# First batch's loads moved ahead of A, A loaded in two halves, values projected in the other PSUM half, and a new order of the first quarter

**Trace summary.** The page is one execution under the profiler, slowest core; times in us unless marked ns, Lnnn a source line. Parts: engine busy times, 40 slices in busy tenths (PEclk is TensorE's granted clock), DMA queues, the critical chain, the costliest instruction groups (busy, mean ns, idle before and its releaser), DMA issues.

```text
span 245.1 us, 8399 instructions; the slowest of 8 cores (241.7 to 245.1 us)
## 1 busy us (share of the span) xinstructions
PE 214.1 (87%) x3757; PEld 144.8 (59%) x3757; DVE 143.5 (59%) x284; ACT 125.1 (51%) x195; POOL 80.8 (33%) x108
## 2 busy tenths in 40 slices
PE   5595797999996978999997999899999999897852
PEld 5354685744475777678655786347687765533420
DVE  0664761450009973229964615816798877697984
ACT  2066141717663913693457654588692622756430
POOL 1000697101101252112273133234622446355315
PEclk9999999999999995999999999999999999999999
DMA  7899982999570003009400000000000100110104
GB/s 164 265 285 300 350 271 52 156 150 151 155 202 12 3 5 87 3 0 281 195 4 3 5 3 0 3 0 3 3 5 4 48 7 3 48 45 0 43 0 171
DMA packets 9299, 21.35 MB, mean 87 GB/s; under 512 B 672, under 2 KB 4896, under 8 KB 8624
## 3 DMA queue, kind: packets, MB, share of 16 engines
q1 hardware_dynamic: 8832, 17.68, 23.8%
q0 software_dynamic: 432, 3.15, 8.6%
HBM read 21.87 MB, written 2.10 MB: 98 GB/s over the span
## 4 chain that ended last, share of the span: by engine, by line
PE 61%; DMA 10%; DVE 8%; POOL 7%; issue 6%; SPq 5%; ACT 3%; DVEq 0%; POOLq 0%; ACTq 0%
PE half_a L918 10%; PE half_a L935 7%; PE half_b L971 7%; DMA agk<-in_AwT 6%; PE half_b L992 6%; SPq L300 5%; POOL colsum L395 5%; DMA ctx_in<-in_ctx 4%; PE half_a L831 4%; PE half_b L831 4%; PE half_a L971 3%; PE half_b L1023 3%; PE half_b L935 3%; PE half_a L992 2%; PE half_a L876 2%
## 5 line engine op out<-in xcount | busy, mean ns | idle before, releaser
L971 PEld LDWEIGHTS half_b<-k_pad,q_exp 64*64 64x64 f32 x768 | 23.4, 135 | 4.7 <-issue 4.7
L426 POOL TENSOR_TENSOR probs<-probs,p_rs 128x512 f32<-128x512 f32 x12 | 12.5, 1048 | 40.9 <-DVE p_rs L1412 40.9
L971 PE MATMUL half_b<-k_pad,q_exp 64*64 64x32 f32 x768 | 24.8, 220 | 0.0
L992 PE MATMUL half_b<-pT,v_exp 32*32 32x32 f32 x1536 | 17.6, 195 | 5.1 <-issue 3.8
L992 PEld LDWEIGHTS half_b<-pT,v_exp 32*32 32x32 f32 x1536 | 15.4, 106 | 8.4 <-issue 7.5
L406 POOL TENSOR_SCALAR ve<-ssq 128x1 f32<-128x1 f32 x14 | 3.1, 219 | 47.8 <-ACT passed L571 47.6
L918 PE MATMUL half_a<-agk,norm_own 128*128 128x288 f32 x64 | 18.2, 438 | 0.0
L1290 DVE TENSOR_REDUCE k_nmax<-ctx_in 128x1 f32<-128x1024 f32 x4 | 4.9, 1217 | 22.4 <-DMA ctx_in<-in_ctx 22.4
L641 ACT ACTIVATE q_exp<-half_b,q_bias,q_scale 128x512 f32<-128x512 f32 x24 | 16.4, 791 | 2.9 <-PE half_b L831 2.9
L571 ACT ACTIVATE passed<-rows_x,nm 128x1024 f32<-128x1024 f32 x14 | 16.1, 1148 | 0.4
L918 PEld LDWEIGHTS half_a<-agk,norm_own 128*128 128x128 f32 x64 | 13.0, 208 | 4.2 <-issue 1.0
(11 more groups left out here) (240 smaller groups left out, 482.5 us busy)
## 6 DMA issues: line engine op xcount, KB each, us to landing
row_const<-in_rows SPq DMA_DIRECT2D x1, 2304.0 KB, 12.9
ctx_in<-in_ctx SPq DMA_DIRECT2D x4, 512.0 KB, 6.9
rows_x<-in_x SPq DMA_DIRECT2D x4, 512.0 KB, 14.0
agk<-in_AwT SPq DMA_DIRECT2D x1, 2048.0 KB, 14.4
bw<-in_BwT SPq DMA_DIRECT2D x1, 2048.0 KB, 22.2
out<-rows_x SPq DMA_DIRECT2D x8, 256.0 KB, 2.1
ctxT_own<-in_ctxT SPq DMA_DIRECT2D x3, 512.0 KB, 10.6
norm_own<-in_xT SPq DMA_DIRECT2D x3, 512.0 KB, 7.5
```

Of the source, the lines that this page charges most:

```text
L426: G.tensor_tensor(w, w, scale.unsqueeze(2).broadcast_to([P, TPB, 2 * HD]), ALU.mult).then_inc(w_done, 1)
L971: mm = nc.tensor.matmul(ps[c, i * 2 * HD:(i + 1) * 2 * HD], q_exp[b][c, t, :], k_pad[b % 2][c, t * HD:(t + 2) * HD], start=False, stop=(i ...
L992: mm = nc.tensor.matmul(ps[c, i * 2 * HD:(i + 1) * 2 * HD], v_exp[b][c, t, :], pT[b][c, t, :], start=True, stop=True)
```

**Old kernel.**

- time, median of 2 runs: 246.65 us (245.78 to 247.51)
- profiled execution: 246.86 us; its span 245.1 us on the slowest core
- cores' spans: 241.7 to 245.1 us
- busy: PE, DVE, ACT, POOL: 87%, 59%, 51%, 33%

**Task.**

```python
x = x + tanh(g_xattn[0]) * L0_xattn(layernorm(x), ctx, ctx)
x = x + tanh(g_ffn[0]) * L0_ffn(layernorm(x), A_w, B_w, Wq_w, keys)
x = x + tanh(g_xattn[1]) * L1_xattn(layernorm(x), ctx, Wq, bq, Wk, bk, Wv, bv, Wo, bo)
x = x + tanh(g_ffn[1]) * L1_ffn(layernorm(x), quantized gate / up / down weights)

# L0_xattn: linear attention over 8 heads of 16 channels
qh = softmax(q, over a head's channels); kh = softmax(k, over the 1024 positions)
kvs = einsum('bnhd,bnhe->bhde', kh, vh); out = einsum('bnhd,bhde->bnhe', qh, kvs)
# L0_ffn: 64 experts of rank 8, the best 16 by a router
scores = (x @ Wq_w.T) @ keys.T; gate = softmax over the 16 best, 0 elsewhere
out = ((x @ A_w.T) * gate of its expert) @ B_w.T * 2
# L1_xattn: q from x, k and v from ctx (1x1 projections), each position attends to a window of 16
# L1_ffn: int8-quantized rows, silu(gate) * up, clipped to +-10, quantized again, down projection
```

**Modification.** The loads of batch 0 (context, transposed context, x, transposed x) go out before A. A is loaded in two halves of four chunks, each with its own semaphore. Batch 0's values are projected into banks 2 and 3 of `half_a` in place of banks 1 and 2 of `half_b`, so they no longer wait for the copied keys; batch 0's key projection is split around `spread_max(0)`; batch 1's key projection now waits for the copied values. The lists of TensorE, VectorE, ScalarE and GpSimd are reordered, among them: batch 0's whole first layer ahead of batch 1's, `project_v(1)` right behind `rank_up(0, 7)`, and GpSimd's issue of the three feed-forward weight loads behind `weights(0, 0)`.

```diff
@@ -212,7 +212,7 @@
         ps_a = [half_b, half_a, half_a, half_a]
         ps_bc = [half_b, half_b, half_b, half_a]
         all_banks = [True, False, False, True]
-        v_bank = [1, 2, 2, 2]
+        v_half, v_bank = half_a, 2
         ffn_bank = [2, 2, 0, 2]
 
         def bank_of(b, g):
@@ -245,7 +245,7 @@
 
 
         const_in = sem("const_in"); gates_in = sem("gates_in"); bf_in = sem("bf_in"); router_in = sem("router_in")
-        aw_in = sem("aw_in"); bw_in = sem("bw_in"); rows_in = sem("rows_in"); weights_in = sem("weights_in")
+        aw_in = [sem(f"aw_in{i}") for i in range(2)]; bw_in = sem("bw_in"); rows_in = sem("rows_in"); weights_in = sem("weights_in")
         x_in = [sem(f"x_in{i}") for i in range(B)]
         xT_in = [sem(f"xT_in{i}") for i in range(B)]
         ctx_loaded = [sem(f"ctx_loaded{i}") for i in range(B)]
@@ -253,7 +253,7 @@
         tanh_done = sem("tanh_done"); scaled = sem("scaled"); zeroed = sem("zeroed"); filled = sem("filled")
         gk_mm = sem("gk_mm"); gk_done = sem("gk_done")
         kmax_done = sem("kmax_done"); kdiag_done = sem("kdiag_done"); kmax_mm = sem("kmax_mm"); shift_done = sem("shift_done")
-        ek_done = sem("ek_done"); krs_done = sem("krs_done"); kvs_mm = sem("kvs_mm"); kvs_done = sem("kvs_done")
+        ek_done = sem("ek_done"); kvs_mm = sem("kvs_mm"); kvs_done = sem("kvs_done")
         stat = sem("stat"); agg = sem("agg"); rows_var = sem("rows_var")
         sum_done = [sem(f"sum_done{i}") for i in range(4)]; mean_done = [sem(f"mean_done{i}") for i in range(4)]
         sq_done = [sem(f"sq_done{i}") for i in range(4)]
@@ -261,7 +261,7 @@
         nb_done = {i: sem(f"nb_done{i}") for i in (2, 3)}; nb0_done = [sem(f"nb0_done{i}") for i in range(B)]; gate_scaled = sem("gate_scaled")
         eq_done = sem("eq_done")
         colsum_done = sem("colsum_done"); colsum_mm = sem("colsum_mm"); colsum_in = sem("colsum_in")
-        out0_mm = sem("out0_mm"); rden_done = sem("rden_done"); o0_done = sem("o0_done"); x1T_done = sem("x1T_done"); x1_mm = sem("x1_mm")
+        out0_mm = sem("out0_mm"); inverse_done = sem("inverse_done"); o0_done = sem("o0_done"); x1T_done = sem("x1T_done"); x1_mm = sem("x1_mm")
         z_mm = sem("z_mm"); sc_done = sem("sc_done"); top_done = sem("top_done"); route = sem("route")
         exp_route = sem("exp_route"); rest_route = sem("rest_route"); gate_sum = sem("gate_sum"); gate_rs = sem("gate_rs"); gate_done = sem("gate_done")
         zc_done = sem("zc_done"); zg_done = sem("zg_done"); zT_mm = sem("zT_mm"); zT_done = sem("zT_done"); out1_mm = sem("out1_mm")
@@ -299,6 +299,10 @@
             def load(dst, src, done):
                 sp.dma_start(dst, src).then_inc(done, 16)
 
+            def load_aw(i):
+                part = slice(i * NCH // 2, (i + 1) * NCH // 2)
+                load(aw[:, part], AwT[:, part, :], aw_in[i])
+
             def load_ctx(a):
                 if a >= 2:
                     after(kmax_done, a - 1)
@@ -335,18 +339,19 @@
             load(flat(probs0[:, :, :])[0:ROUTER, 0:T + EXPERTS], router[:, :], router_in)
             load(const[:, :], packed[:, :], const_in)
             load_ctx(0)
-            load_ctx(1)
-            load_x(0)
             load_ctxT(0)
             load(gate_in[:, :], gates.partition_broadcast(P), gates_in)
+            load_x(0)
+            load_xT(0)
+            load_aw(0)
+            load_ctx(1)
+            load_aw(1)
             load_ctxT(1)
             load_x(1)
-            load(aw, AwT[:, :, :], aw_in)
-            load_xT(0)
-            load_x(2)
             load_xT(1)
             load(const_bf[:, :], packed_bf[:, :], bf_in)
             load(bw[:, :, :], BwT[:, :, :], bw_in)
+            load_x(2)
             load_x(3)
             load_ctx(3)
             load_xT(2)
@@ -385,8 +390,10 @@
 
             def add_chunks(j):
 
+                if j % 4 == 0:
+                    pool.wait_ge(aw_in[j // 4], 16)
                 if j == 1:
-                    pool.wait_ge(aw_in, 16)
+                    pool.wait_ge(aw_in[0], 16)
                     pool.wait_ge(gk_done, 1)
                     first = agk[:, 0, :]
                 else:
@@ -470,27 +477,27 @@
 
             fill()
             rstd_rows(0)
-            rstd_rows(1)
             add_chunks(1)
             add_chunks(2)
             add_chunks(3)
             add_chunks(4)
             add_chunks(5)
+            rstd_rows(1)
             add_chunks(6)
             add_chunks(7)
             rstd(1, 0)
-            load_weights()
             rstd(1, 1)
             rstd(2, 0)
+            weights(0, 0)
             rstd(0, 2)
-            weights(0, 0)
+            load_weights()
             weights(0, 1)
             weights(0, 2)
             weights(0, 3)
+            rstd(2, 1)
             add_x(2)
-            rstd(2, 1)
+            rstd(3, 0)
             rstd(1, 2)
-            rstd(3, 0)
             rstd(0, 3)
             weights(1, 0)
             scale_gate(0)
@@ -628,7 +635,7 @@
             def copy_v(a):
                 act.wait_ge(v_mm, a + 1)
                 need(act, vT_done, 2 * a)
-                A.activation(v_pad[:, PADL:PADL + T], wide(ps_a[a], v_bank[a]), ACT.Identity, bias=bias[:, 2:3]).then_inc(v_done, 1)
+                A.activation(v_pad[:, PADL:PADL + T], wide(v_half, v_bank), ACT.Identity, bias=bias[:, 2:3]).then_inc(v_done, 1)
 
             def copy_q(b, part):
 
@@ -682,20 +689,20 @@
                 A.activation(tanh_v[h], gate_v[h], ACT.Tanh, scale=0.5).then_inc(act_tanh[h], 1)
 
             tanh_gates()
+            exp_k(0)
             copy_k(0)
-            exp_k(0)
+            exp_q(0)
+            copy_v(0)
+            copy_k(1)
             exp_k(1)
-            copy_v(0)
-            exp_q(0)
+            keep_x1(0)
             exp_q(1)
-            copy_k(1)
-            sum_x(2)
-            keep_x1(0)
             mean(1, 0)
             spread(1, 0)
             keep_colsum()
             exp_routes(0)
             keep_x1(1)
+            sum_x(2)
             mean(1, 1)
             sum_x(3)
             spread(1, 1)
@@ -826,10 +833,11 @@
 
         @block.tensor
         def _(pe):
-            def halves(ps, bank, lhsT, rhs, done):
-                for n in range(2):
+            def halves(ps, bank, lhsT, rhs, done, parts=range(2)):
+                for n in parts:
                     mm = nc.tensor.matmul(ps[:, bank + n, :], lhsT, rhs[:, n * HALF:(n + 1) * HALF], start=True, stop=True)
-                mm.then_inc(done, 1)
+                if 1 in parts:
+                    mm.then_inc(done, 1)
 
             def transposes(ps, bank, src, count, done):
                 for j in range(count):
@@ -869,8 +877,6 @@
                 pe.wait_ge(eq_done, a + 1)
                 pe.wait_ge(kvs_done, a + 1)
                 pe.wait_ge(k_done, a + 1)
-                if a == 0:
-                    pe.wait_ge(v_done, 1)
                 for j in range(NCH):
                     col = (j % 2) * 2 * P
                     mm = nc.tensor.matmul(ps_a[a][:, j // 2, col:col + P + HEADS], query_buf[a][:, j * P:(j + 1) * P], kvs[a][:, :],
@@ -893,7 +899,7 @@
                     mm = nc.tensor.matmul(routed(1, cols), ones[:, :], colsum[:, cols], start=True, stop=True)
                 mm.then_inc(colsum_mm, 1)
 
-            def project_k(a):
+            def project_k(a, parts=range(2)):
                 pe.wait_ge(ctx_loaded[a], 16)
                 if a < 2:
                     pe.wait_ge(const_in, 16)
@@ -902,17 +908,19 @@
                     pe.wait_ge(sum_done[2], a)
                 if a == 1:
                     pe.wait_ge(gk_done, 1)
-                halves(ps_a[a], 1, wk, ctx_in[a % 2][:, :], k_mm)
+                    pe.wait_ge(v_done, 1)
+                halves(ps_a[a], 1, wk, ctx_in[a % 2][:, :], k_mm, parts)
 
             def rank_down(a, j):
 
                 if j == 0:
                     pe.wait_ge(x1T_done, a + 1)
                     if a == 0:
-                        pe.wait_ge(aw_in, 16)
                         pe.wait_ge(gk_done, 1)
                     if a == 1:
                         pe.wait_ge(colsum_in, 1)
+                if a == 0 and j % 4 == 0:
+                    pe.wait_ge(aw_in[j // 4], 16)
                 for n in range(2):
                     cols = slice(n * NR // 2, (n + 1) * NR // 2)
                     mm = nc.tensor.matmul(routed(a, cols), norm_buf[a][:, j * P:(j + 1) * P], agk[:, j, cols],
@@ -939,10 +947,11 @@
 
             def project_v(a):
                 if a == 0:
-                    pe.wait_ge(k_done, 1)
+                    pe.wait_ge(ctx_loaded[a], 16)
+                    pe.wait_ge(const_in, 16)
                 else:
                     pe.wait_ge(zT_done, a + 1)
-                halves(ps_a[a], v_bank[a], wv, ctx_in[a % 2][:, :], v_mm)
+                halves(v_half, v_bank, wv, ctx_in[a % 2][:, :], v_mm)
 
             def project_q(b):
                 pe.wait_ge(xn2_done, b + 1)
```

(53 more changed lines are left out.)

**After the run.** Slower: a run takes 4.9% more time than it did.

| | |
|---|---|
| time after, median | 258.85 us (before, on the same chip, 247.39 us) |
| ratio to before | 1.0488, 95% interval 1.0449 to 1.0528 |
| cores' spans in the profiled executions | 250.4 to 257.5 us after, 241.7 to 245.1 us before |
| mean granted clock of the cores | 0.954 to 0.966 after, 0.976 to 0.993 before |

In some executions the cores of a die run at a lower granted clock (0.84 to 0.91) and take longer; ratios leave these out, and by the ratio the change costs about 12.0 us.

What follows compares the result with a forecast made beforehand. Where the change acts, TensorE was taken as held by inputs, not its own work. Gains of 2.3 + 2.7 = 5 us, with some 0.3 from a smaller wait, take 246.65 to about 241.4 us, range 237.5 to 245.3.

Steps and rivals of the forecast that it cites:

- an earlier half of A: Start of the kernel: half of A lands before the second batch's tiles, so the first rank_up begins about 2.3 us earlier.
- A's sum would no longer be last: Start of the kernel: GpSimd's additions start near 19 us and end near 34, so that chain stops being the last.
- x of batch 1 lands near 28 us: First quarter: batch 1's x arrives at 28 us, its add starts at about 36 to 37.5 against 33.25 before.
- The context lands near 65 us instead of 73.64: Batch 0's scores: earlier batch 1 value projection and later weight loads should land the context load near 65 us.
- That frees 1.67 and 1.06 us of TensorE: The earlier context removes the 1.67 us wait before the key projection and probably 1.06 us at 91.07, about 2.7 us.
- the forecast gain of 5 us: Whole kernel: 2.3 us at the first rank_up plus 2.7 us of later TensorE waits.
- The weight loads move beside the attention: Batch 0's attention: moving the weight loads behind batch 1's values was counted as help for the context, with no cost term.
- way to be slower: Batch 1's data some 4 us later, TensorE idle from 28 to 40, weights costing more: about 252 us; slower by over 2%: 0.07.

**Why the prediction was wrong.**

**The cause of the loss.** TensorE's instructions are themselves brought by the DMA engines, in packets of 16 KB (29 packets for its 7514 matmuls and weight loads, so about 256 in each), and the change put 3.15 MB of weight loads, 78.8 to about 102 us, beside a part of the program that uses up instructions fast. A group of batch 0's attention is 128 matmuls with 128 weight loads, done in 1.3 to 1.9 us; so a block of 256 instructions lasts about 2 us there. In the changed kernel TensorE stopped three times, for 5.35, 2.67 and 3.00 us, 127 and 128 matmuls apart: 44 to the end of the group, 16 of another step and 67 from the first stop to the second, 61 that were left and 67 to the third. With only the line of the weight loads moved back, the changed kernel took 246.6 us, 1.000 of the time before. With only that line moved in the kernel before, it took 257.75 us. With one of the three loads late it took 252.61 us and had one long stop. With 16 matmuls and their 16 weight loads added at the very start, all three stops moved by exactly 16 matmuls.

**What a stop waits for.** The DMA view, asked for one tenth of a microsecond at a time, shows when each packet of the instruction queue moves. The changed kernel's core 0:

| packet moves, us | stop ends, us | length of the stop, us |
|---|---|---|
| 87.6 | 90.46 | 5.35 |
| 95.7 | 97.91 | 2.67 |
| 100.6 | 102.84 | 3.00 |

On the eight cores there are 24 such stops, from 1.31 to 6.06 us long, and every one ends 2.2 to 2.9 us after a packet. In the kernel before, 18 stops of 0.19 to 1.67 us at these places end 2.3 to 2.9 us after one. What differs is when the packet moves: with the DMA engines free, mostly 1.0 to 1.3 us after TensorE has crossed the border before it (in a few cases up to 2.0); under the weight loads 2.7 to 5.7 us after. So the stops are waits for the next packet of instructions, and what lengthens them is that the packet itself moves late while the weights move.

The page "Runtime: NRT & Kernel Launch" of the Trainium skill, section "Instruction fetch mechanics", says that an engine's instructions are refilled in blocks of 16 KiB, 256 instructions, by a DMA queue of the engine's own; 29 packets with 0.48 MB in the instruction queue, and stops 127 and 128 matmuls with their weight loads apart, agree. It also says that crossing a block is mostly hidden. With free DMA engines the rows show stops of 0.2 to 0.7 us at the first two of these borders, where one shows, and 0.85 to 1.7 at the third; under the weight loads 1.3 to 6.1 us on the eight cores, and there the measurement decides.

**How 11 us of stops become 12 us of time.** From the first attention group to the first scores of batch 1 the changed kernel's core 0 took 37.0 us, and with the weight loads moved back 24.9 us (the windows view: us, busy of each engine, PEclk, DMA share, GB/s):

```profile
80.70:117.70 37.00, 25.90 (x593) 20.90 (x593) 12.79 (x23) 14.41 (x26) 8.20 (x13) 0.77 0.57 101
78.60:103.50 24.90, 21.81 (x594) 17.25 (x593) 12.01 (x22) 14.45 (x26) 7.23 (x12) 1.00 0.08 24
```

The difference is 12.1 us, beside 12.25 us between the medians of the two kernels (258.85 less 246.6). On the eight cores the stretch took 35.0 to 38.7 us in the changed kernel, 24.4 to 27.5 with the weight loads back, and 24.0 to 28.1 in the kernel before. Idle time of TensorE on core 0 is 11.1 us (37.00 less 25.90) against 3.1 us, 8.0 us more. The same work, 593 and 594 matmuls, is busy for 25.90 against 21.81 us, 4.1 us more, at a mean granted clock of 0.77 against 1.00. Two rows of the changed kernel show the clock around the first stop:

```profile
84.00:88.00 4.00, 1.10 (x87) 0.87 (x86) 3.70 (x9) 2.23 (x5) 1.70 (x2) 0.86 0.96 139
88.00:92.00 4.00, 1.54 (x47) 1.48 (x47) 0.00 (x0) 0.47 (x1) 1.33 (x4) 0.50 1.01 150
```

TensorE worked 1.10 of 4 us, and then the granted clock was 0.50 (1.2 GHz); 16 matmuls of batch 2's first layer right behind that stop took 3.31 us, and 2.12 with the weight loads back. The lower clock came with the stops and went with them; it is a third of their price.

Step by step:

- *TensorE waits for A and its sum at the start, so an earlier half of A brings the first `rank_up` forward by 2.3 us.* Mis-sized; it is about 1 us at most. That A's sum would no longer be last was right: it was done at 36.4 us on the slowest core, and the column sum started at 41.09, behind batch 1's output and the last steps of batch 0's projection. That x of batch 1 lands near 28 us was about right as well (issued at 11.75 us; the median of the four x loads is 16.0 us to landing), and its add began at 36.1 to 37.7 us on six cores, as forecast. But the prediction measured the gain against the slowest core, whose column sum started at 38.83 us. The median core before started it at 37.4 us, and after at 37.2; the first `rank_up` began at 47.4 against 48.5 us. With the weight loads moved back it began at 48.6, so nothing of this is left. On the slowest core after, batch 1 came later still, at 40.23 us: VectorE waited 3.83 us for `spread_max(1)`, which stands behind two steps of `rank_down` in TensorE's new list.
- *The context lands near 65 us instead of 73.64.* Right in place, too large as a gain: the reduction began at 63.2 to 67.9 us on the eight cores, but 73.64 was again the latest core. The medians are 70.0 us before and 65.4 after. With the weight loads at their old place in the changed kernel it is 67.3, and with their move alone in the kernel before 69.5, so more of it came with the new order than with the weight loads, whose move the prediction counted as a help. Which line of the new order brought it was not tested alone.
- *That frees 1.67 and 1.06 us of TensorE.* The first went, but only some cores had it: from batch 0's query projection to its first attention group the slowest core before took 18.85 us, two others 17.3 and 18.0, the remaining five 16.7 to 16.8 us, and all cores after took 16.7 us. The second stayed: with the weight loads moved back the wait for `pT` was 1.05 us on core 0. Together with the step above, the forecast gain of 5 us was not there: with the weight loads at their old place and the rest of the change kept, the kernel took 1.000 of the time before, interval 0.995 to 1.005.
- *The weight loads move beside the attention, and the sum has no term for it.* This is the step that failed most: it was taken as nothing, and it cost 12 us. The prediction counted the move only as a help for the context; that the weights there could "cost more" stood only in its way to be slower, without a size. It did not ask what else uses the DMA engines. In the trace before, the same 3.15 MB moved from 40 to 63 us at a DMA share of 0.90 with TensorE busy in every microsecond, and looked free:

```profile
52.00:56.00 4.00, 4.00 (x11) 1.70 (x10) 1.91 (x6) 0.41 (x1) 0.00 (x0) 1.00 1.03 152
q8 instruction: 1, 0.02, 0.2%
```

  It was free because TensorE did 84 matmuls in those 24 us, so a block of instructions lasted longer than the whole stretch: one packet of the instruction queue from 38 to 64 us (the last row), where the attention needed five from 78 to 104.
- *The way to be slower: batch 1's data 4 us late and TensorE idle from 28 to 40 us, for 252 us.* Its direction came true, but its time was too low and its mechanism another: from 28 to 40 us TensorE's idle stretches on the slowest core are 0.53 and 0.87 us.

Shown: the weight loads' place makes the loss, the stops follow the traffic, they stand at fixed places of the instruction list, 127 and 128 matmuls with their weight loads apart, and each ends 2.2 to 2.9 us after a packet of instructions has moved. Not shown: why about 2.5 us pass between the packet and TensorE's next matmul, and why the packet is late among the weights' packets (its turn in the DMA engines, or its source in memory).

**What to carry to other kernels.**

Before moving a large transfer, look at how many instructions the engines use up where it will run: here a stretch of many small matmuls used up a block of about 256 instructions in some 2 us of work, and a stretch of large ones needed one packet in 24 us, so big loads belong beside the large ones. An idle stretch laid to "issue" inside a group without a semaphore, at the same instruction on every core and about 128 matmuls with their weight loads after the last, is probably such a border; the DMA view in narrow windows shows whether a packet of the instruction queue moved some 2.5 us before it ended. And take the gain of a wait from several cores, not from the slowest core's trace alone, since a wait that one core has may not be there on the others.

**What the runs showed that was not expected.**

- A border between blocks of instructions cost up to 1.7 us of TensorE in the small matmuls of `attend` with free DMA engines, and 1.3 to 6.1 us with 3.15 MB of weight loads beside it. The instructions moved in those 26 us were 0.08 MB.
- The packet that a border needs moves only after TensorE has crossed the border before it: mostly 1.0 to 1.3 us after with free DMA engines, 2.7 to 5.7 us after under the weight loads.
- A load of 2304 KB by SyncE's queue did the same: its longest stops were 2.8 to 4.8 us on the four cores whose mean clock was 0.972 to 0.983.
- 32 instructions that do nothing, written in TensorE's list, did not raise the count of instructions (8403 with and without them) and moved no stop, while 16 more matmuls with their weight loads made it 8435 and moved all three.
- One small VectorE instruction, the bias of batch 1's norm on 128x1 numbers, took 1.35 us in the changed kernel, beside a GpSimd addition, where it took 0.16 us in the kernel before.
